# An RWKV-6 block pair on one Trainium2 core: the next tile's mixes go inside the recurrence, the constants are multiplied earlier, and the first tile projects R before V

## The chip, the cores and the metric

One core of one Trainium2 chip. The time is that of one launch of the program on the device, in microseconds (us). All data are fp32. In this text PE is TensorE, DVE is VectorE, ACT is ScalarE and POOL is GpSimd; they run side by side and meet at semaphores.

## The reference

Two RWKV-6 layers, one after the other, on x of 2 x 512 x 512 (batch, time, channels). A layer is:

```python
xa = ln(x);  sx = shifted(xa) - xa                 # shifted by one time step
t  = tanh((xa + sx * maa_x) @ maa_w1)              # 5 x 32 hidden values
xw, xk, xv, xr, xg = xa + sx * (maa_f + t_f @ maa_w2_f)
w = exp(-exp(time_decay + tanh(xw @ td_w1) @ td_w2))
r, k, v = xr @ Wr.T, xk @ Wk.T, xv @ Wv.T;  g = silu(xg @ Wg.T)
# per head of 16 channels, per time step:
out = r . (u * k v + S);   S = k v + w * S
x = x + (groupnorm(out) * g) @ Wo.T
xc = ln(x);  sx2 = shifted(xc) - xc
x = x + sigmoid((xc + sx2*fr) @ Wfr.T) * (relu((xc + sx2*fk) @ Wfk.T)**2 @ Wfv.T)
```

## The kernel before

Time is cut into four tiles of T = 128 steps; with two layers there are eight tiles, n = 0 to 7, of both batches each. Every engine runs its own program, a list written out by hand: a part for the first tile (the prologue), `tile` for each n (in which m = n + 1 and p = n + 2 are the next tiles), and a last tile with code of its own. The order of the calls in `tile` on each engine is all the scheduling there is.

The recurrence over the 128 steps of a tile is done by levels of doubling. `scale_level(i)` on DVE multiplies half of R and half of K by decay products of level i, and `copy_halves(i)` on ACT copies the other halves. For short distances POOL multiplies R with K (`products`, 17 chunks of 512 columns), PE sums them over the channels of a head (`sum_pairs`, nine pairs of chunks, p = 0 to 8), and DVE multiplies the sums with V (`use_pairs`). For long distances PE forms K times V blocks (`state_products`, turns t = 0 to 15), DVE masks each one (line 1220), and PE applies R to them (`apply`). The last sum in PSUM buffer PO is closed by eight transposes at line 829. This stretch, from `state_products(0..3)` to line 829, is called the recurrence below; the stretch with the nine `sum_pairs` is called the pair stage. In between lie the group norm, the output projection Wo (line 576), the second layer norm and the feed-forward parts (Wfk at line 567, Wfr at 576, Wfv at 585).

Within iteration n the program also prepares tile m:

- `difference_a` on DVE (lines 993, 994, 999): the shifted difference SX of XA and the input of `hidden`; `weight_a` of ACT has written XA, from the transposes `turn_a` of PE.
- `hidden` on PE (609, 612), `hidden_tanh` on ACT (371, 373), then for each of W, K, V a `mix` on PE (625) that `scale_mix` on DVE reads (1019), and for R and G `mix_r_g` in two steps (639) with `scale_mix_half` (1032). POOL adds XA to each scaled mix (`add_mix`, 274).
- `decay_hidden` (649) and `decay` (661) for w, `project` (567) for K, V, R and G, and copies of ACT out of PSUM: `take_k`, `take_v`, `take_r`, `take_gate`, `take_decay`.

Before the change, `difference_a`, `hidden`, and the mixes W and K of tile p = n + 2 stand in the pair stage of iteration n; mix V of tile m and three of the four column groups of K stand in the recurrence of iteration n. `scale_level(0)` and `(1)` stand in front of the uses of the pairs, and each `scale_level` ends with a multiplication of the decay constants for the next level (line 1061, from 512 columns at level 0 to 8 at level 6).

The weights of layer 1 are loaded by SyncE behind the last use of those of layer 0, each behind a semaphore of its projection.

Of the kernel before, what the change touches and what calls it, by code (L numbers as in the profile page):

```python
# [30 lines left out]
VEC_FIRST, VEC_LAYER, VEC_TILE = 66, 12, 74  # L31
# [5 lines left out]
def build(nc, x_in, vec_in, maa1_in, maa2_in, dec1_in, dec2_in, sq_in, st_in, const_in, out):  # L37
# [6 lines left out]
    with ctx:  # L44
# [118 lines left out]
        ADD_W_AT = 16  # L163

        MIX_AFTER_MASK = {9: F_V}
        MIX_DONE = {F_W: 2, F_K: 4, F_V: 6, F_R: 9, F_G: 10}
        NKEY = 3
# [14 lines left out]
        def heads_of(t, b):  # L182
            return t.rearrange("p (g b h) -> p g b h", g=G, b=B)[:, :, b, :]

# [84 lines left out]
        def _(pool):  # L269
# [40 lines left out]
            def last_products(m, p, lp):  # L310

                products(m, True, AHEAD, ADD_W_AT)
                if lp is not None:
                    add_mix(p, F_W)
                products(m, True, ADD_W_AT, NCH)

                pool.wait_ge(s["scaled"], (m + 1) * LEVELS)

            def tile(n, l, tau, ln, lp, opens, t0p):
# [6 lines left out]
                for f in (F_V, F_R, F_G):  # L326
                    add_mix(m, f)

                if ln is not None:
                    first_products(m, True, 0, AHEAD, p + 1 if lp is not None else m + 1)  # L330
                    last_products(m, p, lp)
# [3 lines left out]
                if lp is not None:  # L335
                    add_mix(p, F_K)
# [4 lines left out]
            last_products(0, 1, 0)  # L341
            add_mix(1, F_K)
# [4 lines left out]
        def _(act):  # L347
# [5 lines left out]
            def weight_a(m, l):  # L353

                act.wait_ge(s["turned_a"], m + 1)
                for g in range(G):
                    last = nc.scalar.activation(XA[:, g, :, 1:T + 1], PM[:, g * BT:(g + 1) * BT].rearrange("p (b t) -> p b t", b=B), ACT.Identity,
                                                scale=VEC[:, l, V_LN1W, g:g + 1], bias=VEC[:, l, V_LN1B, g:g + 1])
# [17 lines left out]
            def decay_hidden_tanh(m):  # L376
                act.wait_ge(s["dhid_ready"], m + 1)
                nc.scalar.activation(DTH[:, :], PM[:, 0:T], ACT.Tanh).then_inc(s["dhid_tanh"], 1)
# [19 lines left out]
            def take_r(m):  # L398
                act.wait_ge(s["r_ready"], m + 1)
                nc.scalar.activation(RB[0][:, :], PM[:, :], ACT.Copy).then_inc(s["r_copied"], 1)  # L400
# [76 lines left out]
            def tile(n, l, tau, ln, lp, opens, t0p):  # L477
# [7 lines left out]
                for j in range(1, len(ORDER)):  # L485
                    take_kt(n, j)
                if nxt:
                    decay_hidden_tanh(m)

# [3 lines left out]
                if nxt:  # L493
                    take_k(m)
# [4 lines left out]
                if nxt:  # L499
                    take_decay(m, ln)  # L500
# [6 lines left out]
                if nxt:  # L507
                    take_v(m)
                deviations(n + 3, 0, 2 * B if lp is not None else B)
# [3 lines left out]
                weight_c(n, l)  # L513
# [5 lines left out]
                if nxt:  # L519
                    take_gate(m)  # L520
                ffn = KTS[1]
# [4 lines left out]
                if nxt:  # L526
                    copy_halves(m, 2)
                act.wait_ge(s["fr_ready"], (n + 1) * B)
                nc.scalar.activation(FGATE, PM[:, :], ACT.Sigmoid).then_inc(s["fr_gate"], 1)
                if nxt:  # L530
                    take_vt(m)
                    copy_halves(m, 3)
                if lp is not None:
                    hidden_tanh(p)

            act.wait_ge(s["const_loaded"], 32)
# [4 lines left out]
            decay_hidden_tanh(0)  # L541
            take_k(0)
            take_decay(0, 0)
            take_v(0)
            take_r(0)
            copy_halves(0, 0)
            take_gate(0)
            deviations(2, B, 2 * B)
            copy_halves(0, 1)
            act.wait_ge(s["mixed"], NF)  # L550
            weight_a(1, 0)
            copy_halves(0, 2)
            take_vt(0)
            copy_halves(0, 3)
            hidden_tanh(1)
# [4 lines left out]
        def _(pe):  # L560
            HALVES = (range(0, G // 2), range(G // 2, G))

# [35 lines left out]
            def turn_a(m):  # L598
                to_channels(m, lambda g: PM[:, g * BT:(g + 1) * BT], flat(SQ), s["normed_a"], s["turned_a"])

            def turn_c(n):
                to_channels(n, lambda g: EX[g // 2][:, g % 2 * BT:(g % 2 + 1) * BT], flat(XM), s["normed_c"], s["turned_c"])
# [40 lines left out]
            def decay_hidden(m):  # L643
                pe.wait_ge(s["mixed"], m * NF + F_W + 1)
                pe.wait_ge(s["mix_scaled"], m * 2 * NF + 2 * F_V + 1)
                x = MX[MXBUF[F_W]]
                for g in range(G):
                    for b in range(B):
                        last = nc.tensor.matmul(PM[b * DD:(b + 1) * DD, 0:T], DEC1[:, g, :], x[:, g, b, :], start=(g == 0), stop=(g == G - 1))
# [78 lines left out]
            def key_columns(m, l, groups):  # L728
                pe.wait_ge(s["kt_copied"], m * 2 * len(ORDER))
                project(m, l, F_K, "Wk", PT, "k_ready", groups)  # L730
# [9 lines left out]
            def last_tile(n, l):  # L740

                pe.wait_ge(s["kv_masked"], (n + 1) * NTURN)
                for b in range(B):
                    pe.wait_ge(s["gnormed"], n + 1 + b)
# [3 lines left out]
                pe.wait_ge(s["gcentred"], n + B)  # L748
                for b in range(B):
# [23 lines left out]
            def tile(n, l, tau, ln, lp, opens, t0p):  # L773
# [3 lines left out]
                if nxt:  # L777
                    pe.wait_ge(s["mix_scaled"], m * 2 * NF + MIX_DONE[F_K])
                else:
                    pe.wait_ge(s["ffn_gated"], n * B)  # L780
# [28 lines left out]
                if nxt:  # L809
                    decay_hidden(m)  # L810
# [3 lines left out]
                if nxt:  # L814
                    key_columns(m, ln, (0,))
# [4 lines left out]
                if nxt:  # L820
                    key_columns(m, ln, (1,))
                apply(n, (14, 15))
                if nxt:
                    key_columns(m, ln, (2,))
# [611 lines left out]
```

## Time and profile before

| | |
|---|---|
| time, median of 3 runs | 979.99 us (977.44 to 981.22) |
| time of the profiled execution | 977.61 us |
| its span, first to last instruction | 975.8 us |
| PE busy | 885.7 us, 91% of the span |
| DVE busy | 650.4 us, 67% |
| mean granted TensorE clock | 0.938 |

Rows of a timeline give: start, length, engine, line, operation, what it writes and reads, count; in square brackets the idle time of that engine in front of it, and what ended it. A matmul's length includes its passage through the array, so that lengths of neighbours overlap; work is better read from start to start. The granted clock of TensorE is a share of 2.4 GHz: 1.00 is 2.4 GHz and 0.50 is 1.2 GHz.

### The profile page before, as it was taken

The page shows a single profiled execution, that of the slowest core. Times are in us where ns is not written, and L with a number is a line of the kernel's source. Part 1 is how long each engine was busy: PE and PEld are TensorE (multiplying, and loading weights), DVE is VectorE, ACT ScalarE, POOL GpSimd, SP SyncE. Part 2 cuts the span into 40 slices and gives each one's busy share as a digit, 9 for nine tenths or more (in the row PEclk, how much of TensorE's full clock was granted, in tenths as well). Part 3 has the DMA queues.
Part 4 walks back from the last instruction along what each step waited for, and adds up shares of the span by engine and source line. Part 5 has one row for each costly group of instructions (what it writes and reads, how often), then busy time and mean ns, then how long its engine had stood idle before and what let it go on. Part 6 is the DMA issues. An engine that isn't in the chain of part 4 may idle for free. (4 is left out here: it accounts for less than half of the span.)

```text
span 975.8 us, 15239 instructions
## 1 busy us (share of the span) xinstructions
PE 885.7 (91%) x5920; PEld 611.2 (63%) x5920; DVE 650.4 (67%) x1170; ACT 312.1 (32%) x506; POOL 295.4 (30%) x195
## 2 busy tenths in 40 slices
PE   3985899999999999999999999998999999997768
PEld 2672487746866488655866478654877468753635
DVE  3427954888458874788468974688448894479561
ACT  2043214342244314332145313541144322442122
POOL 0424411442025331353015431254115420353000
PEclk9696599999999899998999999998999899998979
DMA  9300000000000002300001110000000000000000
GB/s 342 145 1 0 1 2 1 1 1 0 0 0 0 0 3 87 130 1 1 1 26 62 44 45 1 1 1 23 0 0 0 0 23 1 1 1 22 2 0 22
DMA packets 5076, 24.13 MB, mean 25 GB/s; under 512 B 608, under 2 KB 1248, under 8 KB 2848
## 3 DMA queue, kind: packets, MB, share of 16 engines
q1 hardware_dynamic: 5024, 23.41, 6.5%
q8 instruction: 36, 0.59, 0.2%
q14 instruction: 16, 0.13, 0.0%
HBM read 21.31 MB, written 2.10 MB: 24 GB/s over the span
## 5 line engine op out<-in xcount | busy, mean ns | idle before, releaser
L306 POOL TENSOR_TENSOR PR<-RB,KB 128x512 f32<-128x512 f32 x80 | 97.5, 1230 | 110.3 <-PE EX L690 62.3
L274 POOL TENSOR_TENSOR MX<-MX,XA 128x1024 f32<-128x1024 f32 x32 | 69.3, 2175 | 203.4 <-DVE MX L1032 168.5
L690 PE MATMUL EX<-PR,CONST 64*64 64x512 f32 (+1 forms) x352 | 62.4, 629 | 15.7 <-issue 9.5
L300 POOL TENSOR_TENSOR PR<-RB,KB 128x512 f32<-128x512 f32 x16 | 37.8, 2379 | 124.8 <-DVE SQ L985 90.8
L1220 DVE TENSOR_TENSOR ST<-EX,CONST 128x512 f32<-128x512 f32 x64 | 41.9, 687 | 49.7 <-PE EX L702 49.4
L625 PE MATMUL PM<-TH,MAA 32*128 32x256 f32 x192 | 58.3, 456 | 10.8 <-DVE MX L1019 9.9
L585 PE MATMUL PO<-Wfv,KT 128*128 128x512 f32 x112 | 64.6, 717 | 0.0
L567 PE MATMUL PT<-MX,Wk 128*128 128x256 f32 x256 | 64.5, 398 | 0.0
L1080 DVE TENSOR_TENSOR QB<-EX,VB 128x512 f32<-128x512 f32 x56 | 38.5, 688 | 38.0 <-PE EX L690 37.9
L576 PE MATMUL PO<-Wo,XM 128*128 128x512 f32 x128 | 58.6, 611 | 2.2 <-DVE XM L1169 1.5
L306 POOL TENSOR_TENSOR XM<-RB,KB 128x512 f32<-128x512 f32 x40 | 47.2, 1189 | 42.6 <-PE EX L690 42.6
L567 PE MATMUL PT<-XC,Wv 128*128 128x256 f32 x256 | 59.4, 385 | 0.5
L625 PEld LDWEIGHTS PM<-TH,MAA 32*128 32x128 f32 x192 | 39.8, 217 | 31.9 <-DVE MX L1019 17.7
L1057 DVE TENSOR_TENSOR RB<-RB,WT 128x512 f32<-128x512 f32 x56 | 40.4, 721 | 27.3 <-ACT RB L400 22.4
L567 PE MATMUL PM<-MX,Wr 128*128 128x256 f32 x256 | 57.7, 379 | 0.0
L567 PE MATMUL PT<-MX,Wg 128*128 128x256 f32 x256 | 57.6, 379 | 0.0
L567 PEld LDWEIGHTS PT<-MX,Wk 128*128 128x128 f32 x256 | 47.3, 194 | 11.9 <-issue 5.6
L567 PEld LDWEIGHTS PM<-MX,Wr 128*128 128x128 f32 x256 | 48.1, 190 | 9.2 <-issue 3.3
L567 PEld LDWEIGHTS PT<-XC,Wv 128*128 128x128 f32 x256 | 47.3, 189 | 10.4 <-issue 3.5
L567 PE MATMUL PO<-MX,Wfk 128*128 128x256 f32 x224 | 52.1, 386 | 0.0
L382 ACT ACTIVATE KB<-PT 128x1024 f32<-128x1024 f32 x8 | 8.2, 1024 | 136.3 <-PE PT L567 136.3
L567 PEld LDWEIGHTS PT<-MX,Wg 128*128 128x128 f32 x256 | 47.6, 190 | 5.9
(177 smaller groups left out, 1822.1 us busy)
## 6 DMA issues: line engine op xcount, KB each, us to landing
Wk<-squares SPq DMA_DIRECT2D x2, 1024.0 KB, 7.7
Wv<-squares SPq DMA_DIRECT2D x2, 1024.0 KB, 9.5
Wr<-squares SPq DMA_DIRECT2D x2, 1024.0 KB, 8.1
Wg<-squares SPq DMA_DIRECT2D x2, 1024.0 KB, 9.1
Wo<-squares SPq DMA_DIRECT2D x2, 1024.0 KB, 11.5
Wfk<-squares SPq DMA_DIRECT2D x2, 1024.0 KB, 12.3
Wfr<-squares SPq DMA_DIRECT2D x2, 1024.0 KB, 13.3
Wfv<-squares SPq DMA_DIRECT2D x2, 1024.0 KB, 14.3
```

Source lines behind the costliest of these rows:

```text
L274: nc.gpsimd.tensor_tensor(mx[:, :, :, :], mx[:, :, :, :], XA[:, :, :, 1:T + 1], ALU.add).then_inc(s["mixed"], 1)
L300: nc.gpsimd.tensor_tensor(o[:, :], RB[0][:, k0:k0 + nb], KB[0][:, k0:k0 + nb], ALU.mult).then_inc(s["product_ready"], 1)
L306: nc.gpsimd.tensor_tensor(o[:, :].rearrange("p (k t s) -> p k t s", t=h, s=h), r.unsqueeze(3).broadcast_to(shape), k.unsqueeze(2).broadcas ...
L382: nc.scalar.activation(KB[0][:, :], PT[:, :], ACT.Copy).then_inc(s["k_copied"], 1)
L567: last = nc.tensor.matmul(out_ps[:, go * BT:(go + 1) * BT], w[:, gi, go * P:(go + 1) * P], rhs[:, gi, :, :], start=(gi == 0), stop=(gi == ...
L576: last = nc.tensor.matmul(out_ps[:, b * E:(b + 1) * E], lhs[:, g, b, :], w[:, g, :], start=(g == 0), stop=(g == G - 1))
L585: last = nc.tensor.matmul(PO[:, b * E:(b + 1) * E], KTS[1][:, g * BT + b * T:g * BT + (b + 1) * T], W["Wfv"][:, g, :], start=(g == 0), sto ...
L625: last = nc.tensor.matmul(PM[:, g * BT:(g + 1) * BT], w2[:, g * P:(g + 1) * P], th, start=True, stop=True)
L690: last = nc.tensor.matmul(EX[h][to:to + 64, j * BT:j * BT + wide], heads, PR[BUFFER[PAIRS[p][h]]][rows, lo_col:lo_col + wide], start=True, ...
L1057: step(nc.vector.tensor_tensor(halves(RB[(i + 1) % 4][:, :], h)[1], halves(RB[i % 4][:, :], h)[1], wl.unsqueeze(2).broadcast_to([P, nk, h] ...
L1080: nc.vector.tensor_tensor(QBS[j].rearrange("p (k t s) -> p k t s", t=h, s=h), EX[j][:, :].rearrange("p (k t s) -> p k t s", t=h, s=h), val ...
L1220: nc.vector.tensor_tensor(masked, KV_BANKS[t].rearrange("p (c j) -> p c j", c=C // 2), hmask[h], ALU.mult).then_inc(s["kv_masked"], 1)
```

## The change

In `tile`, on all engines:

- `difference_a` of tile m stands behind the mask of turn 7, and the scaling of the mixes W, K and V behind the masks of turns 11, 13 and 15 (`MIX_AFTER_MASK`). On PE `hidden` and the mixes W, K, V of tile m stand in the recurrence of iteration n; K's projection is in one piece behind it. The pair stage keeps none of these.
- On PE the gate's projection G is cut into column groups (0, 1), (2), (3), with pair sums between them, and pair sums stand between the two halves of Wfr. `gate(n, 0)` follows the use of pair 7.
- R's and G's second half-scalings stand behind the gating of the group norm; behind them a new `scale_weights` multiplies all seven levels of decay constants in a chain, and level 0 of K. `scale_level` is left with R (and from level 1 on K), and level 0 stands behind both `toward` calls of the feed-forward input.
- ACT: `hidden_tanh` stands in front of the last `take_kt`; `take_k`, `take_decay`, `take_v`, `take_r` are later by one place each; `copy_halves(2)` and `(3)` stand on both sides of `take_gate`.
- POOL adds all five mixes in a row, in front of the products.
- In the prologue: `start_layer` behind the first normalisation, a square root of ACT at the very start, R's projection (into PO) in front of V's, no mixes of tile 1; `keep_busy`, matmuls whose result is not used, in several places, and in the last tile too.

```diff
-        MIX_AFTER_MASK = {9: F_V}
+        MIX_AFTER_MASK = {11: F_W, 13: F_K, 15: F_V}
...
+            def keep_busy(bank, count):
+                for _ in range(count):
+                    nc.tensor.matmul(bank, IDENT, CONST[:, 0:2 * P], start=True, stop=True)
...
@@ PE, tile
-                    mix(m, F_V)
+                    hidden(m, ln)
                 state_products(n, (10, 11))
                 turn_k(n, 3)
-                    decay_hidden(m)
+                    mix(m, F_W)
                 apply(n, (10, 11))
                 state_products(n, (12, 13))
-                    key_columns(m, ln, (0,))
+                    mix(m, F_K)
                 state_products(n, (14, 15))
                 apply(n, (12, 13))
-                    key_columns(m, ln, (1,))
+                    decay_hidden(m)
+                    mix(m, F_V)
                 apply(n, (14, 15))
-                    key_columns(m, ln, (2,))
...
                     mix_r_g(m, 0)
-                    project(m, ln, F_K, "Wk", PT, "k_ready", range(NKEY, G))
+                    key(m, ln)
+                pe.wait_ge(s["gnormed"], n + 1)
                     decay(m)
                     project(m, ln, F_V, "Wv", PT, "v_ready", HALVES[0])
                     mix_r_g(m, 1)
-                    project(m, ln, F_V, "Wv", PT, "v_ready", HALVES[1])
-                pe.wait_ge(s["gnormed"], n + 1)
-                    project(m, ln, F_R, "Wr", PM, "r_ready", HALVES[0])
                 by_rows(PO, XM, W["Wo"], s["wo_ready"])
-                    project(m, ln, F_R, "Wr", PM, "r_ready", HALVES[1])
+                    project(m, ln, F_V, "Wv", PT, "v_ready", HALVES[1])
+                    project(m, ln, F_R, "Wr", PM, "r_ready", HALVES[0])
                 turn_c(n)
+                    project(m, ln, F_R, "Wr", PM, "r_ready", HALVES[1])
-                    project(m, ln, F_G, "Wg", PT, "g_ready", HALVES[0])
+                    project(m, ln, F_G, "Wg", PT, "g_ready", (0, 1))
                     turn_a(p)
-                    project(m, ln, F_G, "Wg", PT, "g_ready", HALVES[1])
                     sum_pairs(m, 0, 1)
+                    project(m, ln, F_G, "Wg", PT, "g_ready", (2,))
+                    sum_pairs(m, 1, 2)
+                    project(m, ln, F_G, "Wg", PT, "g_ready", (3,))
+                    sum_pairs(m, 2, 3)
...
-                    hidden(p, lp)
-                        mix(p, F_W)
-                        mix(p, F_K)
...
@@ DVE
+            def scale_weights(n):
+                dve.wait_ge(s["decay_done"], n + 1)
+                for i in range(LEVELS):
+                    wl, wr = pairs(wt(i))
+                    chain(nc.vector.tensor_tensor(wt(i + 1), wl, wr, ALU.mult))
+                dve.wait_ge(s["k_copied"], n + 1)
+                step(scale_key(0))
...
+                    if nxt and t == QUADS - 1:
+                        difference_a(m, ln)
...
@@ PE, prologue
             decay(0)
+            turn_a(1, channels_in_ex)
+            project(0, 0, F_R, "Wr", PO, "r_ready")
             project(0, 0, F_V, "Wv", PT, "v_ready")
-            project(0, 0, F_R, "Wr", PM, "r_ready")
-            project(0, 0, F_G, "Wg", PT, "g_ready")
-            turn_a(1)
-            sum_pairs(0, 0, 3)
-            hidden(1, 0)
-            mix(1, F_W)
-            mix(1, F_K)
+            sum_pairs(0, 0, 1)
+            project(0, 0, F_G, "Wg", PT, "g_ready", (0, 1))
...
@@ PE, last tile: before its waits
+                    keep_busy(PM[:, 0:2 * P], 12 * (1 - b))
+                keep_busy(PM[:, 0:2 * P], 3)
+                    keep_busy(PM[:, 0:2 * P], 4 * b)
+                keep_busy(PM[:, 0:2 * P], 3)
```

## Rows read from the trace of the kernel before

**Rows 1.** The page's first part: busy time of each engine.

```profile
PE 885.7 (91%) x5920; PEld 611.2 (63%) x5920; DVE 650.4 (67%) x1170; ACT 312.1 (32%) x506; POOL 295.4 (30%) x195
```

**Rows 2.** PE timeline: the carry product of tiles 0, 6 and 7.

```profile
120.68 2.20 PE L787 MATMUL PO<-STATE,RB 128*128 128x128 f32 x16
...
790.27 2.05 PE L787 MATMUL PO<-STATE,RB 128*128 128x128 f32 x16
...
898.01 2.05 PE L787 MATMUL PO<-STATE,RB 128*128 128x128 f32 x16
```

**Rows 3.** PE timeline from tile 1's group norm to tile 2's recurrence.

```profile
289.35 1.06 PE L595 MATMUL EX<-CONST,XM 128*128 128x128 f32 x8 [1.05 <-DVE XM L985]
...
320.51 1.99 PE L625 MATMUL PM<-TH,MAA 32*128 32x256 f32 x8
...
325.00 3.02 PE L625 MATMUL PM<-TH,MAA 32*128 32x256 f32 x8 [1.49 <-DVE MX L1019]
327.95 3.78 PE L585 MATMUL PO<-Wfv,KT 128*128 128x512 f32 x4
...
333.14 1.98 PE L585 MATMUL PO<-Wfv,KT 128*128 128x512 f32 x4
...
346.51 0.38 PE L702 MATMUL EX<-VT,SQ 32*128 32x128 f32 x2 [1.62 <-DVE ST L1220]
```

**Rows 4.** DVE timeline: a group norm, a `difference_a`, a `scale_mix`, two late masks.

```profile
260.97 1.23 DVE L1244 TENSOR_REDUCE RD<-PO 128x64 f32<-128x1024 f32 x1 [7.37 <-PE PO L829]
...
268.46 1.23 DVE L1258 TENSOR_TENSOR XM<-XM,RD 128x1024 f32<-128x1024 f32 x1
...
311.52 0.17 DVE L993 COPY CARRYA<-XA 128x8 f32<-128x8 f32 x1
...
312.86 1.67 DVE L999 SCALAR_TENSOR_TENSOR MX<-SX,VEC,XA 128x256 f32<-128x256 f32 x4
...
324.07 1.66 DVE L1019 SCALAR_TENSOR_TENSOR MX<-PM,VEC,SX 128x256 f32<-128x256 f32 x4
...
360.71 1.29 DVE L1220 TENSOR_TENSOR ST<-EX,CONST 128x512 f32<-128x512 f32 x2 [2.24 <-PE EX L702]
```

**Rows 5.** DVE timeline: operations that run beside one of POOL.

```profile
64.52 0.69 DVE L1057 TENSOR_TENSOR RB<-RB,WT 128x512 f32<-128x512 f32 x1 [21.83 <-ACT RB L400]
65.13 1.77 DVE L1059 TENSOR_TENSOR KB<-KB,WT 128x512 f32<-128x512 f32 x1
...
294.26 3.81 DVE L999 SCALAR_TENSOR_TENSOR MX<-SX,VEC,XC 128x256 f32<-128x256 f32 x4
```

**Rows 6.** POOL timeline: the first two products of two tiles.

```profile
290.20 5.15 POOL L300 TENSOR_TENSOR PR<-RB,KB 128x512 f32<-128x512 f32 x2 [15.00 <-DVE SQ L985]
...
849.02 3.50 POOL L300 TENSOR_TENSOR PR<-RB,KB 128x512 f32<-128x512 f32 x2 [14.28 <-ACT RB L400]
```

**Rows 7.** PE timeline of the prologue.

```profile
37.45 0.79 PE L639 MATMUL EX<-TH,MAA 32*128 32x256 f32 x1 [1.75 <-DVE MX L1032]
...
39.45 8.67 PE L567 MATMUL PT<-MX,Wk 128*128 128x256 f32 x32
...
56.26 7.07 PE L567 MATMUL PM<-MX,Wr 128*128 128x256 f32 x32
...
74.36 1.94 PE L595 MATMUL PM<-CONST,SQ 128*128 128x128 f32 x8 [4.12 <-DVE SQ L985]
...
87.22 1.98 PE L690 MATMUL EX<-PR,CONST 64*64 64x512 f32 x8 [6.24 <-DVE RD L1077]
```

**Rows 8.** Windows of the prologue's end: length, busy time (and count) of PE, PEld, DVE, ACT, POOL, granted clock, DMA.

```profile
108.00:118.60 10.60, 7.99 (x33) 2.55 (x32) 10.42 (x20) 4.08 (x7) 1.18 (x2) 0.50 0.01 2
```

**Rows 9.** PE timeline of the last tile.

```profile
917.17 4.14 PE L717 MATMUL PO<-ST,RB 128*32 128x128 f32 x32
...
933.57 8.71 PE L576 MATMUL PO<-Wo,XM 128*128 128x512 f32 x16 [1.49 <-DVE XM L1169]
...
947.79 10.30 PE L762 MATMUL PM<-MX,Wfk 128*128 128x128 f32 x64 [1.95 <-DVE MX L1190]
```

More of the change, by code:

```diff
@@ L308, in products, with last_products @@
                                                 ALU.mult).then_inc(s["product_ready"], 1)
[L310 to L315, printed above, removed]
+            def last_products(m):
+                products(m, True, AHEAD, NCH)
                 pool.wait_ge(s["scaled"], (m + 1) * LEVELS)
@@ L325, in tile @@
                     return
-                for f in (F_V, F_R, F_G):
+                for f in range(NF):
                     add_mix(m, f)
@@ L485, in tile @@
                 for j in range(1, len(ORDER)):
+                    if nxt and j == 3:
+                        hidden_tanh(m)
                     take_kt(n, j)
@@ L507, in tile @@
                 if nxt:
+                    take_decay(m, ln)
+                deviations(n + 3, 0, 2 * B if lp is not None else B)
+                if nxt:
                     take_v(m)
-                deviations(n + 3, 0, 2 * B if lp is not None else B)
+                weight_c(n, l)
                 if nxt:
@@ L531, in tile @@
                     take_vt(m)
-                    copy_halves(m, 3)
-                if lp is not None:
-                    hidden_tanh(p)
+            act.wait_ge(s["tiles_done"], 1)
+            nc.scalar.activation(RSTD[:, 0:1], RD[:, 0:1], ACT.Sqrt)
             act.wait_ge(s["const_loaded"], 32)
@@ L848, in tile @@
                 if nxt:
-                    pe.wait_ge(s["decay_done"], m + 1)
-                    project(m, ln, F_R, "Wr", PM, "r_ready", HALVES[0])
+                    decay(m)
+                    pe.wait_ge(s["k_copied"], m + 1)
+                    project(m, ln, F_V, "Wv", PT, "v_ready", HALVES[0])
+                    mix_r_g(m, 1)
                 pe.wait_ge(s["gated"], n + 1)
@@ L1267, in tile @@
                 nc.vector.tensor_tensor(flat(XM), flat(XM), GT[:, :], ALU.mult).then_inc(s["gated"], 1)
-                if lp is not None:
-                    sums(A_ROWS, t0p)
+                if nxt:
+                    scale_mix_half(m, ln, F_R, 1)
+                    scale_mix_half(m, ln, F_G, 1)
+                    scale_weights(m)
                 for b in range(B):
@@ L1303, in tile @@
                 if nxt:
+                    dve.wait_ge(s["v_ready"], m + 1)
+                toward(XC, MX[1], l, V_FR, s["fr_in"])
+                if nxt:
+                    scale_level(m, 0)
                     scale_level(m, 1)
                     first_pairs(m, ln, 0, 1)
-                toward(XC, MX[1], l, V_FR, s["fr_in"])
                 if nxt:
                     first_pairs(m, ln, 1, 3)
-                if lp is not None:
-                    dve.wait_ge(s["fk_ready"], n + 1)
-                    difference_a(p, lp)
                 if nxt:
@@ L1338, in _ @@
             normalise(flat(SQ), A_ROWS, 0, s["normed_a"])
+            start_layer(0)
             difference_a(0, 0)
```

181 lines of the change are left out of this document (84 added, 97 removed).

## Prediction, made before the changed kernel was run

> **What bounds the kernel now.** The page's first part comes first: PE is busy for 885.7 of 975.8 us [rows 1]. No DMA appears late in the list of waits, so the question is PE's remaining 90 us and the stretches in which it is busy at the lower clock. The carry product, once per tile, cuts the span [rows 2]: 120.7 us before tile 0, six steps of (790.27 - 120.68) / 6 = 111.6 us, one of 107.7 us, and a last tile of 77.8 us. PE's timeline over one step shows that its program is dense except in three places [rows 3]: it waits 1.05 us for the normalised rows, 1.49 us for DVE in front of mix K, and 1.62 us for the first masks. After the second of them the same work costs more: mix K 3.02 us against 1.99 for mix W, four matmuls with Wfv 3.78 against 1.98. So TensorE is at its lower level, 1.2 GHz, in those rows. In the prologue PE waits 4.12 us in front of `turn_a(1)` and 6.24 us in front of the third pair sum [rows 7], and at its end DVE is the bound: 10.42 us busy in 10.60, PE at 0.50 of its clock [rows 8]. In short: steady tiles are bound by PE, the prologue by chains through DVE and POOL, the last tile by a serial chain.
>
> **The steady tile.** No PE work is added to it or taken away; it is moved. What goes, per step:
> - The wait in front of `turn_c`. Between Wo and the turn now stand half of V and half of R instead of half of R alone, about 3.5 us more cover against a wait of 1.05. Gain 1.05.
> - The wait in front of mix K, 1.49, and the lower level behind it, 1.03 + 1.80 = 2.83 [rows 3]. The pair stage has neither the mixes nor the 3 + 2 x 1.66 us of DVE work that belong to them [rows 4]; DVE then has some 39 us of work for 45 us of PE, by adding its rows there. Gain 4.3.
> - The wait for the first masks. Today DVE's last use of a pair starts 1.1 us after its sum, behind level 6 and the second gating. With less in its queue both are done before the sum ends, so I keep 0.5 of the 1.62. Gain 1.1.
>
> That is 6.5 us. What comes:
> - The first pair sum. R's last half now stands behind `turn_c`, so POOL's first two products start later in PE's program. From the end of R's projection PE has half of G and a turn in hand, 4.4 us. The products need ACT's copy of R, 1.0, and 3.50 to 5.15 us [rows 6]: a wait of 0.1 to 1.8. DVE runs `toward`, a two-input SBUF operation, at that time, which is the case of 5.15; I take 1.3.
> - The second sum waits for DVE's use of the first pair, and this now stands behind both `toward` calls and levels 0 and 1. Beside POOL `toward` took 3.81 us, otherwise 1.67 [rows 5, 4]. I take 0.5, bounds 0 and 2.
> - The recurrence. I laid its rows end to end from the masks of turns 4 to 7. `difference_a` takes 3.0 us [rows 4] and ends 0.4 us before PE reaches `hidden`; masks 8 and 9 end 0.1 us before `state_products(10, 11)`; `scale_mix`, 1.66 us in two halves, ends just as PE, busy with an `apply` and a `state_products`, wants the next mix. DVE had slack here: it waited 2.24 us for the late masks [rows 4]. POOL's addition of the W mix is done some 3 us ahead of `decay_hidden`. Hand-offs this tight will cost something: 0.6 in all, bounds 0 and 3.
> - K in one piece must cover the group norm. DVE's chain for it takes 268.46 + 1.23 - 260.97 = 8.7 us [rows 4], of which 1.0 is ACT's copy of K in front of the squaring, now moved behind it; 7.7 is left, and PE has 8.2 (`mix_r_g` and all of K). Nothing. If that cover fails it costs what K lacks, up to 1.
>
> ACT's moved copies have slack: `take_decay` ends some 7 us ahead of Wo's end, and only R's projection, half of V later, waits for it. `hidden_tanh` in front of the last `take_kt` costs 1.3 us of ACT while PE transposes. POOL's R and G additions precede its products by over 10 us. On SyncE the next layer's weights wait for the same projections as before, and `hidden` of tile 4 comes later than before: nothing.
>
> `scale_weights` takes seven steps of DVE out of the pair stage and puts them, with level 0 of K, between the half-scalings and the first residual sum: by halving sizes from 0.7 us an estimated 3.2. It runs beside POOL's two additions, and DVE's multiplication took 1.77 instead of 0.69 beside POOL [rows 5]; I allow 3 us more. PE does all of Wo, 7 us, meanwhile, so the last residual sum is up to 1 us late, and `turn_c` has 2.6 to spare. Charged nothing; uncovered it would be 3 per tile. The Trainium skill, SBUF — State Buffer, "Who interferes with whom", says that a DVE instruction with two SBUF inputs contends with a GpSimd instruction that reads SBUF, and names the wait of the loser as a whole instruction. By that rule one whole addition could hold the chain each time it starts first; the trace shows about 1 us per operation, and the sum keeps to that.
>
> Sum: 6.5 - 1.3 - 0.5 - 0.6 = 4.1 us per step, so 107.5. Six steps: 24.6. The seventh step had no mixes in its pair stage and gets tile 7's `hidden` and mixes W and K, but no `turn_a` (0.9): 107.5 - 0.9 = 106.6 against 107.7, gain 1.1.
>
> **The prologue.** `start_layer` behind the normalisation and the early table load bring everything forward by 2.0 us (bounds 0 and 2.5). The first half of K fills the wait of 1.75 us between the two steps of `mix_r_g` [rows 7], and the second step then runs at 2.4 GHz (1 us less): K ends at 43.1 instead of 48.1. Then decay 1.2, `turn_a(1)` 1.0 and R 7.07: R is there at 52.4 instead of 63.3. V follows until 59.5, by which time POOL has its products, so the first sum starts at 59.5 instead of 74.36 + 1.94 = 76.3. With G in between, the third starts at 66.4 instead of 87.22. From there to the carry product it took 33.5 us, bound by DVE [rows 8]; two `scale_mix` (3.3), the constants' steps (2.8 with their collisions) and some 2 us of waits fall away: 25.5. So 92.4 instead of 120.7, gain 28.3. Bounds: 18, if the early part stays put and the levels collide with POOL as in [rows 5], and 33, if `keep_busy` lifts the clock for the first mixes too. Of tile 1's `hidden` and mixes PE pays in tile 0's recurrence; that is in the 107.5.
>
> **The last tile.** Its chain is unchanged. `keep_busy` fills waits so that the level may not fall: Wo took 8.71 us where 16 such matmuls take 7.0 at 2.4 GHz, Wfk 10.30 [rows 9] where 64 of 128 columns take 7. At most 5; the long wait of the group norm is filled for 12 x 7.07 / 32 = 2.6 us only, so I take 3 (bounds 0 and 5). The slow `apply` in the recurrence, 4.14 [rows 9], stays.
>
> **Sum.** 24.6 + 1.1 + 28.3 + 3.0 = 57.0 us: span 975.8 - 57.0 = 918.8, its execution 977.6 - 57.0 = 920.6. The median lies 2.4 above the profiled execution: 923 us.
>
> **Rivals.**
> - *The clock at the new wait* (12 in 100). The wait in front of the first pair sum grows to 2 us and TensorE falls to 1.2 GHz behind it, as in front of mix K. For it: small sums follow. Against it: projections stand on both sides, and the wait of 1.62 us for the masks did not lower it. Price 0.7 + 2.8 a step, 3.5 x 7 = 25: 948.
> - *DVE bounds the recurrence* (15). The three hand-offs cost 3 us a step instead of 0.6. For it: margins of 0.1 and 0.4. Against it: DVE's 2.24 us of idle time. 2.4 x 7 = 17: 940.
> - *Slower than before* (5). A wait in the recurrence drops the level for the rest of it, as in the last tile: behind a wait in front of `state_products(14, 15)` the last two `apply` took 4.14 us [rows 9] instead of about 2. From `hidden` to line 829 lie 20 us of PE work; at half speed that is 20 x 7 = 140: 1063. It decides from 57 / 7 = 8 us a step. Full projections and mixes are dense there, so I think it improbable.
> - *The prologue gives only its lower bound* (13): 10 less, 933.
> - *Everything hides* (10): no new waits, prologue 33, tail 5: 57 + 17 + 5 + 2 = 81, 899.
> - Forecast 45.
>
> The range reaches from 905 to 948, by the cases around the forecast; what lies outside is the slow rival and the extremes of the last one and the first. A measurement of this kernel tells 0.5% (5 us) from no change; faster 0.93, same 0.02, slower 0.05.
>
> **What would show it.** Carry product of tile 0 near 92 us; steps of 107 to 108; no PE row in the pair stage at half speed; a wait of 1 to 2 us in front of the first pair sum (line 690, HEADU) that was not there; DVE in the recurrence without long idle time, PE idle under 1 us there; Wo in the last tile under 8.7. The forecast is wrong if steps stay above 110 or if PE shows the lower level behind `hidden`.

## The result, and the profile after

The changed kernel takes 929.27 us (median of 4 runs, 929.12 to 931.64) against 980.08 us before (977.44 to 981.22): a ratio of 0.949 with a 95% interval of 0.947 to 0.951, 5.1% faster. The forecast of 923 us is 6 us too low; the range of 905 to 948 holds the time. In the span it is further off: 918.8 us was forecast and 929.8 measured, 11 us more. It set the median 2.4 us above the profiled execution, and here the median lies 2.4 us below it, so luck hides nearly half of the error.

The profiled execution took 931.64 us, its span is 929.8 us. The page's first part, beside [rows 1]:

```profile
PE 877.6 (94%) x6016; PEld 617.3 (66%) x6016; DVE 682.1 (73%) x1170; ACT 312.6 (34%) x507; POOL 287.0 (31%) x195
```

PE has 96 rows more than before (the filling matmuls) and is busy for 8 us less, because its mean granted clock rose from 0.938 to 0.974. The carry product of tiles 0, 6 and 7 in PE's timeline, beside [rows 2]:

```profile
95.82 2.05 PE L786 MATMUL PO<-STATE,RB 128*128 128x128 f32 x16
...
747.89 2.05 PE L786 MATMUL PO<-STATE,RB 128*128 128x128 f32 x16
...
856.66 2.05 PE L786 MATMUL PO<-STATE,RB 128*128 128x128 f32 x16
```

| stretch | before | after | gain | forecast gain |
|---|---|---|---|---|
| to tile 0's carry product | 120.7 | 95.8 | 24.9 | 28.3 |
| six steps | 669.6 | 652.1 | 17.5 | 24.6 |
| seventh step | 107.7 | 108.8 | -1.0 | 1.1 |
| last tile | 77.8 | 73.1 | 4.7 | 3.0 |
| span | 975.8 | 929.8 | 46.0 | 57.0 |

So 11 us of the forecast are missing: 9 in the steps and 3 in the prologue, while the last tile gave 2 more than forecast. Two windows over whole steps show what a step looks like now. Columns: length, busy time (and count) of PE, PEld, DVE, ACT, POOL, granted clock, DMA share, GB/s.

```profile
313.85:422.63 108.78, 105.29 (x740) 73.93 (x736) 84.35 (x141) 37.90 (x61) 36.23 (x25) 0.98 0.15 49
640.51:747.89 107.38, 103.74 (x740) 72.93 (x736) 84.28 (x141) 37.90 (x61) 35.89 (x25) 1.00 0.01 5
```

The second is the only step of the seven at full clock; its 107.38 us lie beside the forecast's 107.5. The other six take 108.8 to 109.0. Before, PE waited in front of `turn_c`, mix K and the masks [rows 3]. PE's timeline of one step after the change:

```profile
228.86 1.99 PE L624 MATMUL PM<-TH,MAA 32*128 32x256 f32 x8
...
263.39 1.04 PE L594 MATMUL EX<-CONST,XM 128*128 128x128 f32 x8
...
272.14 1.09 PE L688 MATMUL EX<-PR,HEADU 64*64 64x256 f32 x16
273.16 1.99 PE L566 MATMUL PT<-MX,Wg 128*128 128x256 f32 x8
277.93 0.75 PE L688 MATMUL EX<-PR,CONST 64*64 64x256 f32 x8 [2.77 <-DVE OE L1091]
278.61 3.55 PE L566 MATMUL PT<-MX,Wg 128*128 128x256 f32 x8
...
302.68 1.88 PE L584 MATMUL PO<-Wfv,KT 128*128 128x512 f32 x4
...
316.78 0.38 PE L700 MATMUL EX<-VT,SQ 32*128 32x128 f32 x2 [0.88 <-DVE ST L1233]
```

`turn_c` (263.39), the mixes and Wfv have neither a wait nor a slow row; the masks' wait is 0.88 instead of 1.62. A new wait of 2.77 us stands in front of the second pair sum. In four of the seven steps, this one among them, TensorE is at 1.2 GHz behind it: the same eight rows of G take 1.99 us at 273.16 and 3.55 us at 278.61. DVE's timeline says who is late:

```profile
268.44 3.72 DVE L1003 SCALAR_TENSOR_TENSOR XC<-SX,VEC,XC 128x256 f32<-128x256 f32 x4
272.08 2.82 DVE L1073 TENSOR_TENSOR RB<-RB,WT 128x512 f32<-128x512 f32 x2
274.82 1.76 DVE L1044 TENSOR_TENSOR KB<-KB,WT 128x512 f32<-128x512 f32 x1
276.51 1.27 DVE L1091 TENSOR_TENSOR OE<-EX,VB 128x512 f32<-128x512 f32 x2
```

DVE has no idle time here. The first pair's use (276.51) is the fourth in the queue, behind the second `toward`, R of levels 0 and 1, and K of level 1. Meanwhile POOL runs its products:

```profile
269.15 2.72 POOL L300 TENSOR_TENSOR PR<-RB,KB 128x512 f32<-128x512 f32 x2 [13.84 <-ACT RB L395]
271.84 1.68 POOL L306 TENSOR_TENSOR PR<-RB,KB 128x512 f32<-128x512 f32 x1
274.33 3.39 POOL L306 TENSOR_TENSOR PR<-RB,KB 128x512 f32<-128x512 f32 x2 [0.81 <-DVE RB L1073]
```

The four DVE groups take 3.72, 2.82, 1.76 and 1.27 us. Undisturbed the first takes 1.67 [rows 4], and the next two 0.69 for each operation [rows 5], so 1.38 and 0.69. The last is not stretched although POOL's products run beside all of it: one of its inputs lies in PSUM. The Trainium skill, SBUF — State Buffer, "Who interferes with whom", states just that: a DVE instruction with at most one SBUF input, outside the 2-port perf modes, does not contend with GpSimd. By that rule the uses are free of POOL and everything in front of them is not; the trace agrees, 0.64 us per use against 1.41 and 1.76 per multiplication. It is not always DVE that is stretched: in the kernel before, three multiplications of DVE at 290.03 to 291.9 us took 0.69 us each beside POOL's first product, and POOL's two took 5.15 us [rows 6] instead of the 2.72 of now.

### The profile page after: what moved, and what is told of

Its sections match the earlier page's. It is cut to its first block, busy times and chain, and to the rows that moved or that the text cites. A ratio compares the mean times of both kernels' runs of the same rounds, so it can differ in the third digit from the quotient of the medians.

```text
span 929.8 us, 15416 instructions
## 1 busy us (share of the span) xinstructions
PE 877.6 (94%) x6016; PEld 617.3 (66%) x6016; DVE 682.1 (73%) x1170; ACT 312.6 (34%) x507; POOL 287.0 (31%) x195
## 4 chain that ended last, share of the span: by engine, by line
PE 85%; DVE 9%; issue 3%; ACT 1%; DMA 0%; POOL 0%; DVEq 0%; SPq 0%; ACTq 0%; POOLq 0%
PE PT L566 16%; PE EX L688 7%; PE PO L575 7%; PE PO L566 6%; PE EX L700 6%; PE PM L575 5%; PE PO L715 5%; PE PO L584 5%; PE PM L624 5%; PE PT L665 4%; PE PM L566 4%; PE EX L638 2%; PE PO L827 2%; PE PM L608 2%; DVE XC L1003 1%
## 5 line engine op out<-in xcount | busy, mean ns | idle before, releaser
L306 POOL TENSOR_TENSOR PR<-RB,KB 128x512 f32<-128x512 f32 x80 | 100.6, 1269 | 66.5 <-PE EX L688 34.2
L1073 DVE TENSOR_TENSOR RB<-RB,WT 128x512 f32<-128x512 f32 x56 | 51.5, 919 | 23.7 <-ACT KB L420 14.9
L566 PE MATMUL PT<-MX,Wg 128*128 128x256 f32 x256 | 66.2, 410 | 0.1
L419 ACT ACTIVATE RB<-RB 128x512 f32<-128x512 f32 x56 | 36.3, 648 | 69.5 <-DVE KB L1044 41.1
L566 PE MATMUL PT<-MX,Wk 128*128 128x256 f32 x256 | 59.4, 390 | 0.0
L300 POOL TENSOR_TENSOR PR<-RB,KB 128x512 f32<-128x512 f32 x16 | 22.8, 1442 | 106.7 <-ACT RB L395 106.7
L566 PEld LDWEIGHTS PO<-MX,Wfk 128*128 128x128 f32 x224 | 41.4, 190 | 17.3 <-issue 12.3
L584 PE MATMUL PO<-Wfv,KT 128*128 128x512 f32 x112 | 52.3, 599 | 0.0
L575 PE MATMUL PM<-Wfr,XC 128*128 128x512 f32 x112 | 51.8, 605 | 0.0
L624 PE MATMUL PM<-TH,MAA 32*128 32x256 f32 x192 | 50.4, 407 | 0.6 <-ACT TH L366 0.5
L566 PE MATMUL PM<-MX,Wr 128*128 128x256 f32 x224 | 50.6, 379 | 0.0
```

What stands on the lines that cost most here:

```text
L306: nc.gpsimd.tensor_tensor(o[:, :].rearrange("p (k t s) -> p k t s", t=h, s=h), r.unsqueeze(3).broadcast_to(shape), k.unsqueeze(2).broadcas ...
L566: last = nc.tensor.matmul(out_ps[:, go * BT:(go + 1) * BT], w[:, gi, go * P:(go + 1) * P], rhs[:, gi, :, :], start=(gi == 0), stop=(gi == ...
L575: last = nc.tensor.matmul(out_ps[:, b * E:(b + 1) * E], lhs[:, g, b, :], w[:, g, :], start=(g == 0), stop=(g == G - 1))
L584: last = nc.tensor.matmul(PO[:, b * E:(b + 1) * E], KTS[1][:, g * BT + b * T:g * BT + (b + 1) * T], W["Wfv"][:, g, :], start=(g == 0), sto ...
L624: last = nc.tensor.matmul(PM[:, g * BT:(g + 1) * BT], w2[:, g * P:(g + 1) * P], th, start=True, stop=True)
L1073: last = nc.vector.tensor_tensor(halves(RB[(i + 1) % 4][:, :], h)[1], halves(RB[i % 4][:, :], h)[1], wl.unsqueeze(2).broadcast_to([P, nk, ...
```

## Experiments

Each kernel is the changed one with a single edit unless said otherwise, timed with 4 runs beside the kernel before; ratios are to the kernel before, with 95% intervals. Its medians were 979.7 to 981.4 us.

### The changed kernel again

> The changed kernel itself, for a second profile and times beside the others. If TensorE's clock falls at fixed places, the steps repeat within 0.3 us (109.0, 109.0, 108.8, 108.9, 109.0, 107.4, 108.8); if its falls depend on the execution, single steps differ by 1.5 us or more and the time lies anywhere in 927 to 938.

928.92 us, ratio 0.948 (0.947 to 0.950). The seven steps are 109.53, 107.38, 108.76, 108.91, 109.01, 109.01 and 108.77 us. The step at full clock is now the second, not the sixth, with the same 107.38 us, here as a window:

```profile
205.70:313.08 107.38, 103.74 (x741) 72.92 (x737) 84.37 (x141) 37.91 (x61) 35.88 (x25) 1.00 0.00 0
```

The other six all have one stretch of some 4 us at 1.2 GHz, five behind the second pair sum and one (335 to 339 us) in the recurrence. So from the second step on a fall of the clock adds 1.4 to 1.6 us to a step, its work is otherwise constant, and in which steps it falls differs from execution to execution. The last tile has no fall in its recurrence here and takes 71.9 us instead of 73.1.

### The first pair's use ahead of level 1

```diff
                     scale_level(m, 0)
-                    scale_level(m, 1)
                     first_pairs(m, ln, 0, 1)
+                    scale_level(m, 1)
```

> The changed kernel waits 2.8 us in each step in front of the second pair sum, for DVE's use of the first pair, and the projection behind it runs at 1.2 GHz. Here that use stands ahead of level 1 on DVE. Theory A (the order on DVE behind the first pair is the cause): the use ends about 3 us earlier, just as PE arrives, the wait and the 1.6 us of low clock go, steps of 108.9 us become 104.5 to 105.5, the time 929 becomes 900 to 907. Rival B (DVE has no slack here, the wait moves to the third sum or to POOL's products of level 1): steps stay within 1 us of 108.9, the time at 922 to 929.

919.04 us (910.41 to 923.04), ratio 0.937 (0.931 to 0.943): 10 us less than the changed kernel. The mean granted clock was 0.991 in the run of 910.41 us and 0.970 in that of 923.04. PE at the sums:

```profile
271.49 0.66 PE L688 MATMUL EX<-PR,CONST 64*64 64x256 f32 x8 [0.25 <-DVE OE L1091]
272.08 1.99 PE L566 MATMUL PT<-MX,Wg 128*128 128x256 f32 x8
274.87 1.09 PE L688 MATMUL EX<-PR,CONST 64*64 64x512 f32 x8 [0.80 <-DVE RD L1094]
```

The wait falls from 2.77 to 0.25 (0.80 of it comes back at the third sum) and G keeps 2.4 GHz. Of the steps four have no fall of the clock and take 105.3 to 106.4 us; three have one, in the recurrence, and take 106.86, 108.90 and 112.16. Windows of one good step and of the fall in that long one:

```profile
200.91:306.64 105.73, 103.81 (x741) 72.95 (x737) 84.73 (x141) 38.01 (x61) 35.03 (x25) 1.00 0.00 0
...
644.00:664.00 20.00, 19.93 (x122) 16.20 (x119) 7.28 (x14) 0.28 (x1) 6.41 (x3) 0.66 0.00 0
```

PE does the same 103.8 us of work as in the quiet step above, with 1.9 us of idle time instead of 3.6. In the second window it is busy for 19.93 of 20 us and its clock is down to 0.66 on average. The place is the recurrence. In all, the low stretches of the steps are no shorter than in the changed kernel (some 24 us against 20), so this edit's 10 us are those of the wait: quiet steps lost 2.0 us each.

### The uses of pairs 0 and 1 ahead of level 1

```diff
                     scale_level(m, 0)
+                    first_pairs(m, ln, 0, 2)
                     scale_level(m, 1)
-                    first_pairs(m, ln, 0, 1)
...
-                    first_pairs(m, ln, 1, 3)
+                    first_pairs(m, ln, 2, 3)
```

> Level 1 on DVE stands behind the uses of pairs 0 and 1 both. With pair 0's use alone ahead of level 1 the median was 919.0, waits of 0.25 and 0.8 us were left in front of the second and third sums, and steps without a low clock took 105.4 us. Theory A (order on DVE, continued): the 0.8 us goes, level 1 no longer runs beside POOL's products, quiet steps take 104.4 to 104.8, time 905 to 915, with the spread that the clock makes. Rival B (level 1 is now late for POOL's products of level 2): a wait of 1 us or more in front of the fourth sum, quiet steps 105.4 or more, time 919 or more.

918.96 us (914.57 to 925.66), ratio 0.937 (0.933 to 0.941): the same as with one use moved. The wait at the third sum is gone. Instead every recurrence now has a fall of the clock, five short ones of some 4 us (steps of 106.3 to 107.2 us) and two of 14 us (steps of 111.4). PE's timeline in one of the long ones:

```profile
219.28 1.45 PE L624 MATMUL PM<-TH,MAA 32*128 32x256 f32 x6
220.80 3.06 PE L700 MATMUL EX<-VT,KT 64*128 64x128 f32 x16
223.79 1.92 PE L715 MATMUL PO<-ST,RB 128*32 128x128 f32 x16
225.64 1.98 PE L647 MATMUL PT<-MX,DEC 128*64 128x128 f32 x16
227.55 3.78 PE L624 MATMUL PM<-TH,MAA 32*128 32x256 f32 x8
231.25 3.68 PE L715 MATMUL PO<-ST,RB 128*64 128x128 f32 x16
```

None of these rows shows idle time. Mix V takes 3.78 us where it took 1.99 (228.86 above).

### The second `toward` behind the first use

```diff
-                toward(XC, MX[1], l, V_FR, s["fr_in"])
                 if nxt:
                     scale_level(m, 0)
                     scale_level(m, 1)
                     first_pairs(m, ln, 0, 1)
+                toward(XC, MX[1], l, V_FR, s["fr_in"])
```

> The second call of toward (Wfr's input) stands behind the use of the first pair, as in the kernel before; levels 0 and 1 stay ahead of it. Theory A (order on DVE): the wait in front of the second sum goes, but toward, 3.7 us beside POOL, now delays the use of the second pair, and the third sum waits 1 to 2 us: steps of 106 to 107.5, the time 910 to 920. Rival B (the collision of toward with POOL's products is the price wherever it stands): the same wait, moved by one sum, time 925 to 930. Rival C (nothing is lost behind it): 900 to 907.

934.47 us, ratio 0.953 (0.952 to 0.955): 5 us slower than the changed kernel, with two waits in a step:

```profile
277.22 1.09 PE L688 MATMUL EX<-PR,HEADU 64*64 64x256 f32 x16 [0.50 <-POOL PR L300]
...
285.19 1.82 PE L688 MATMUL EX<-PR,CONST 64*64 64x512 f32 x8 [2.44 <-DVE RD L1094]
```

The second sum, between the two, has no wait, and the third waits 2.44 us. The `toward` (4.54 us in this step, from 279.85) is owed before the third sum anyway, so the wait moved one sum along. The time is above all three expectations. The step shown has TensorE at 1.2 GHz behind the third sum; no other step has. But six of the seven have a fall in the recurrence, five of some 4 us (steps of 109.1 to 109.2 us) and one of 14 (115.7).

### Filling the wait

```diff
                     project(m, ln, F_G, "Wg", PT, "g_ready", (2,))
+                    keep_busy(PO[:, 0:2 * P], 5)
                     sum_pairs(m, 1, 2)
```

> Five unused 256-column matmuls (2.2 us at 2.4 GHz) into a free bank in front of the second pair sum of each step; the wait for DVE stays. Theory A (the wait lowers TensorE's clock for the projection behind it): the projection's third group takes 2.0 instead of 3.6 us, steps lose 1.6 us, the time is about 918. Rival B (the low level has another cause, or falls all the same): 929 or more. Rival C (the filler itself delays the sum): above 931.

937.32 us, ratio 0.957 (0.955 to 0.959): 8 us slower than the changed kernel. Two views of it, PE's timeline at the second sum, and a window of the recurrence:

```profile
279.16 2.32 PE L560 MATMUL PO<-CONST 128*128 128x256 f32 x10
282.09 0.66 PE L688 MATMUL EX<-PR,CONST 64*64 64x256 f32 x8 [0.61 <-DVE OE L1092]
```

```profile
222.00:238.00 16.00, 15.94 (x85) 12.88 (x84) 5.06 (x11) 0.28 (x1) 4.74 (x3) 0.57 0.00 0
```

The fill works where it stands: four steps take 107.2 to 108.1 us and no sum is followed by slow rows. But the recurrence fell to 1.2 GHz for 7 to 14 us in three of the seven steps, which then take 110.6 to 113.8 us. The falls at the sum were prevented, and longer ones came elsewhere.

### Without any filling matmuls

```diff
-                for _ in range(count):
+                for _ in range(0):
```

> All keep_busy matmuls are left out. Theory A: they are what shortened the last tile from 77.8 to 73.1 us (Wo 7.1 instead of 8.7, Wfk 7.5 instead of 10.3), and in the prologue they cost about as much as they give, since the four in front of the last pair sum end 2 us behind DVE: carry product of tile 0 at 94 to 97 us, last tile 77 to 78, time 932 to 935. Rival B (they also hold up the early prologue's clock, which the R projection needs): carry product past 99, time 937 or more. Rival C (no effect at all): 929.

937.79 us, ratio 0.956 (0.953 to 0.959), 8.5 us slower than the changed kernel. Tile 0's carry product stands at 96.24 us instead of 95.82; it was at 96.17 in the second execution of the changed kernel, and at 93.6 to 94.6 in the four versions above, whose prologue is the same. So one execution can't tell what the fills of the prologue give; if anything, it is up to 2.6 us. The last tile takes 77.2 us instead of 73.1, and the steps are 1.1 us longer in all; some 3 us of the difference of the medians stay unexplained. Its rows without fills, and then the same rows of the changed kernel:

```profile
890.62 2.01 PE L745 MATMUL EX<-CONST,XM 128*128 128x128 f32 x8 [6.76 <-DVE XM L1178]
894.12 9.13 PE L575 MATMUL PO<-Wo,XM 128*128 128x512 f32 x16 [1.49 <-DVE XM L1182]
...
908.76 8.88 PE L764 MATMUL PM<-MX,Wfk 128*128 128x128 f32 x64 [1.95 <-DVE MX L1203]
```

```profile
875.83 4.50 PE L715 MATMUL PO<-ST,RB 128*32 128x128 f32 x32
...
882.15 5.35 PE L560 MATMUL PM<-CONST 128*128 128x256 f32 x24
...
891.97 7.13 PE L575 MATMUL PO<-Wo,XM 128*128 128x512 f32 x16
...
904.62 7.50 PE L764 MATMUL PM<-MX,Wfk 128*128 128x128 f32 x64 [0.66 <-DVE MX L1203]
```

So nearly all of the last tile's gain, 4.1 of 4.7 us, is the fills. The slow `apply` (4.50) stays in this execution, as forecast; in the second execution of the changed kernel the same two sets of rows took 1.07 us each (at 871.16 and 876.67), so it is a fall that comes and goes.

### The constants back in the levels

The chain of seven multiplications in `scale_weights` is taken out, and each `scale_level` again ends with its own.

> The decay constants are multiplied at the end of each level again, the rest of the change stays. Theory A (DVE is on PE's path only between toward and the use of the first pair): the wait of 2.8 us in front of the second sum grows by the constants of levels 0 and 1, 1.1 us alone and up to 2.9 beside POOL; steps 110 to 112, time 938 to 950. The same work between the half-scalings and the residual sum then costs nothing in the changed kernel. Rival B (the chain there does cost, as it took 5.6 us and delayed both residual sums): steps get shorter than 108.9 by up to 1, time 922 to 929. Rival C: hidden either way, 929.

955.39 us, ratio 0.976 (0.973 to 0.978): 26 us slower. PE at the second sum, and DVE in front of it:

```profile
285.59 1.13 PE L688 MATMUL EX<-PR,CONST 64*64 64x256 f32 x8 [4.77 <-DVE OE L1088]
286.65 2.99 PE L566 MATMUL PT<-MX,Wg 128*128 128x256 f32 x8
```

```profile
279.65 0.68 DVE L1075 TENSOR_TENSOR WT<-WT 128x512 f32<-128x512 f32 x1
...
281.07 1.77 DVE L1044 TENSOR_TENSOR KB<-KB,WT 128x512 f32<-128x512 f32 x1
282.76 1.48 DVE L1075 TENSOR_TENSOR WT<-WT 128x256 f32<-128x256 f32 x1
```

The two multiplications of WT are 0.68 and 1.48 us, and the wait grew from 2.77 to 4.77. That is 14 us in seven steps. The other 10 are the clock: it falls behind the second sum in all seven steps, and in three of them in the recurrence as well. The steps take 110.8 to 114.4 us: the mean of the first six, 112.1, is above the 111.6 of before, so the whole gain of the steps hangs on this part.

### V before R in the first tile

```diff
-            project(0, 0, F_R, "Wr", PO, "r_ready")
             pe.wait_ge(s["k_copied"], 1)
             project(0, 0, F_V, "Wv", PT, "v_ready")
+            project(0, 0, F_R, "Wr", PO, "r_ready")
```

> The first tile projects V before R again, the rest of the change stays. Theory A: R's copy comes 6.9 us later, the first sum then waits for POOL's products, which come at about 64.5 instead of 57.8, while PE would be there at 60: 4 to 5 us later carry product of tile 0 (100), time 933 to 935. Rival B (the chain on DVE from the third sum on has slack against it): carry product at 96 to 97, time 929 to 930.

939.48 us, ratio 0.959 (0.957 to 0.961). The carry product of tile 0 stands at 103.54 us, 7.7 later, which is the whole difference of the two profiled executions; the medians differ by 10.2.

```profile
65.11 1.98 PE L688 MATMUL EX<-PR,HEADU 64*64 64x256 f32 x16 [4.85 <-POOL PR L300]
```

The first sum waits 4.85 us for POOL, whose products need R, and runs at 1.2 GHz; with R first it stands at 60.05 without a wait.

### Two attempts at the recurrence

Both start from the version with both uses moved. In the first, the eight closing transposes of line 827 stand behind `apply(10, 11)`, in the middle of the recurrence, to break up its matmuls of 32 and 64 rows or columns; DVE's group norm then waits for the last two `apply` instead. In the second, three filling matmuls stand in front of mix K, behind a wait for ACT's copies out of their bank.

```diff
                 apply(n, (10, 11))
+                pe.wait_ge(s["pairs_joined"], n + 1)
+                for c in range(C):
+                    last = nc.tensor.matmul(PO[:, c * P:(c + 1) * P], OE[:, c * T:(c + 1) * T], IDENT,
+                                            start=False, stop=True, skip_group_check=True)
...
                 apply(n, (14, 15))
-                (the same lines)
```

```diff
                 state_products(n, (12, 13))
                 if nxt:
+                    pe.wait_ge(s["kt_copied"], (n + 1) * 2 * len(ORDER))
+                    keep_busy(PT[:, 0:2 * P], 3)
                     mix(m, F_K)
```

> Uses of pairs 0 and 1 ahead of level 1 as before, and the eight transposes that close the recurrence (line 827, all 128 rows and columns of the array) stand behind apply(10, 11), between matmuls of 32 rows; DVE's group norm waits for the last apply instead. No PE work is added. Without them there the profile shows TensorE at 1.2 GHz in every recurrence, for 4 us in five steps and for 14 us in two, with PE never idle. Theory A (the dense run of matmuls on a part of the array lets the clock fall, and full ones in between keep it): the low stretches vanish or shorten, steps near 104.5, time 900 to 912. Rival B (what is executed doesn't matter): steps of 106.4 and 111.4 as before, time 915 to 925.

> Uses of pairs 0 and 1 ahead of level 1 as before, and three unused 256-column matmuls on the full array (1.3 us) in front of mix K in the recurrence. Theory A as in the run beside it: the low stretches go, steps of 104.5 + 1.3 = 105.8, time 908 to 916. Rival B: no stretch goes, steps of 107.7 and 112.7, time 924 to 932.

922.82 us (0.940, 0.938 to 0.943) and 927.39 us (0.944, 0.939 to 0.949): neither is better than the 918.96 they start from. Windows of the first, a step without and a step with a fall:

```profile
199.11:304.04 104.93, 103.81 (x740) 72.96 (x736) 84.97 (x141) 38.01 (x61) 36.24 (x25) 1.00 0.00 0
304.04:416.88 112.84, 111.76 (x740) 78.75 (x736) 85.11 (x141) 38.03 (x61) 35.85 (x25) 0.92 0.15 48
```

Four steps take 104.93 to 105.6 us, three take 111.2 to 112.8, with falls of 14 to 17 us. The second's steps take 106.8 us (four) or 108.3 to 108.4 us (three). Its falls in the recurrence are fewer and short, three of some 4 us against five of 4 and two of 14, but the three fills cost 1.3 us in every step (an estimate, 3 x 0.44), which is about what they save.

## Why the prediction was right, and where it was wrong

**The prologue** came by the way forecast: K ends at 42.7 (forecast 43.1), R at 53.0 (52.4), the first sum stands at 60.05 (59.5) and the third at 67.4 (66.4). From there to the carry product it took 28.4 us instead of 25.5, and 24.9 us of gain stand against 28.3. (The forecast's own 66.4 and 25.5 make 91.9 and not the 92.4 that it used, and its terms for K, 2.0, 1.75 and 1, make 4.75 of the 5.0 that it took.) Of the 28.4 us, 1.7 go with the clock: in the version with one use moved, whose prologue is the same, the stretch took 26.7. In the changed kernel TensorE was at 1.2 GHz for some 7 us there, in front of the last sum, and in that version it was not. The same fill is slow in the changed kernel (first) and not in that version:

```profile
89.68 3.78 PE L560 MATMUL PM<-CONST 128*128 128x256 f32 x8
```

```profile
89.15 1.99 PE L560 MATMUL PM<-CONST 128*128 128x256 f32 x8
```

Behind the slow fill DVE waits 0.94 us for the last sum. For the other 1.2 us three multiplications of DVE in that stretch (75.78, 76.97 and 84.91) come into question, which took 1.27, 1.55 and 1.55 us beside POOL's products instead of 0.69; no run tests it. The order of R and V alone is worth 7.7 us of the gain by experiment.

**The steady step at full clock** was forecast at 107.5 and is 107.38, but not by the forecast's terms:

| term, us per step | forecast | measured |
|---|---|---|
| `turn_c` | gain 1.05 | 1.05 |
| mix K and the clock behind it | gain 4.3 | 4.3 |
| first masks | gain 1.1 | 0.7 (1.62 to 0.88) |
| first pair sum | cost 1.3 | 0 (0.79 in the seventh step alone) |
| second pair sum | cost 0.5 (0 to 2) | 2.77 |
| recurrence hand-offs, and all that the other lines miss, by difference | cost 0.6 | gain of 0.9 |

The error in the second sum is hidden by those in the first and in the rest, so that the sum of 107.5 is met by luck. The second sum was mis-sized since the bound of 2 counted one collision, that of `toward`; the three multiplications behind it ran beside POOL as well, at 1.41, 1.41 and 1.76 us instead of 0.69, 2.5 us more. The evidence was in [rows 5]. POOL's first two products took 2.72 us where I had 3.50 to 5.15, which freed the first sum.

**The clock behind the new wait** is the failed step. I had a rival of this name at 12 in 100, at the first sum, with 3.5 us a step, and charged nothing to the forecast. In the profiled execution it happened at the second sum in four of the seven steps; two others had a fall in the recurrence instead. Six falls at some 1.5 us are 9 of the 11 us by which the span lies above its forecast; four of them, 6 us, stand behind the wait. That belonged in the sum, not among the rivals. The cause of these four is shown by three experiments: with the wait cut to 0.25 us, or filled to 0.61, no sum was followed by slow rows, and with the wait at 4.77 all seven were. The 10 us that the moved use was worth are another matter: they are the wait itself, since the falls then came in the recurrence. Of the forecast's signs, steps of 107 to 108 us and a pair stage without rows at half speed did not come true, nor did the wait in front of the first sum.

**DVE bounds the recurrence** did not happen: in the steps no row of PE there waits over 1 us, and `hidden` has no idle time before it. **The slow recurrence**, which I put at 5 in 100 with a stretch of 20 us at half speed, exists in a weak form and by another way: not behind a wait, but with PE busy throughout, for some 4 us in two of the changed kernel's tiles (117 to 122 and 769 to 774 us), and for up to 17 us in versions with fewer waits. In the first of the two this `apply` takes 1.86 us, where the same rows of the next recurrence (226.84) take 1.07:

```profile
117.84 1.86 PE L715 MATMUL PO<-ST,RB 128*32 128x128 f32 x16
```

It stands 12 us behind the start of `hidden` (105.81), and the lower level behind `hidden` was one of the two signs by which the forecast called itself wrong. So by its own words it missed here, in two tiles of seven. The kernel before has no such fall in the recurrence of its seven steps. The price is 1.5 to 8 us a step where it comes, not 20. It came in every step only with both uses moved.

**`scale_weights`** at nothing held. The chain takes 2.38 us in the prologue, where POOL is idle, and 5.63 beside POOL's additions:

```profile
48.26 2.38 DVE L1052 TENSOR_TENSOR WT<-WT 128x512 f32<-128x512 f32 x7 [3.10 <-ACT WT L387]
...
251.19 5.63 DVE L1052 TENSOR_TENSOR WT<-WT 128x512 f32<-128x512 f32 x7
```

The forecast had an estimated 3.2 alone and allowed 3 more, so it had the sum. `turn_c` did not wait, and the constants' move is worth 26 us by the experiment: it shortens DVE's queue in front of the second sum, and with it the wait and the falls behind it. I had counted it only as hidden, and never asked what its absence gives at the sum.

**The last tile** gained 4.7 us where I took 3. The twelve fills last 5.35 us, not 2.6: I divided the time of a projection's rows by its count of rows, but an fp32 matmul of the program is two rows (twelve make x24).

**The best version** is the changed kernel with one or both uses ahead of level 1: 919 us, 1.1% below the changed kernel. Between the two orders the runs show no difference.

**What stays open** is what lets the clock fall in the recurrence. Counted over the seven steps of each profiled execution:

| version | wait at the sum, us | steps with a fall behind it | steps with a fall in the recurrence |
|---|---|---|---|
| constants back in the levels | 4.6 to 4.8 | 7 of 7 | 3 of 7 |
| changed kernel (twice), no fills, V before R | 2.6 to 2.8 | 17 of 28 | 7 of 28 |
| second `toward` behind the first use | 2.3 to 2.5, third sum | 1 of 7 | 6 of 7 |
| wait filled | 0.5 to 0.6 | 0 of 7 | 3 of 7 |
| first use ahead of level 1 | 0.2 to 0.3, third sum 0.5 to 0.8 | 0 of 7 | 3 of 7 |
| both uses ahead | 0.2 to 0.3 | 0 of 7 | 7 of 7 |
| and transposes earlier | 0.2 to 0.3 | 0 of 7 | 3 of 7 |
| and fill in front of mix K | 0.2 to 0.3 | 0 of 7 | 3 of 7 |

Full-array transposes in the middle of the recurrence did not stop the falls (three, of 14 to 17 us). A fill ahead of mix K went with fewer and shorter ones, at its own price. It looks as if a wait at the sums protects the recurrence, which would explain why the fill at the sum lost 8 us, but the version with the wait at the third sum speaks against it: six falls in spite of 2.4 us, and so do the three falls with the longest wait of all. One execution of each version, in a kernel whose falls move between executions, can't decide it.

## What to carry to other kernels

When a change moves work, write out the queue of the slower engine in front of each wait of the bounding engine, and price each instruction of it for whether POOL runs beside it and how many inputs it has in SBUF. A wait of 2.6 us and more on TensorE cost itself and, in more than half of the steps here, 1.5 us of slow rows behind it, so a forecast has to sum both. Once the waits are gone the clock is what is left to measure: compare steps at full clock with each other, and count the falls apart from them.

## What the hardware showed that was not expected

TensorE's granted clock went to 1.2 GHz in stretches in which PE had no idle time, such as 15.94 us busy in 16.00 at a mean of 0.57:

```profile
220.00:236.00 16.00, 15.94 (x84) 12.85 (x83) 5.27 (x12) 0.28 (x1) 4.95 (x3) 0.57 0.00 0
```

This is the version with both uses moved, over the rows shown with it. The same instructions ran at 1.00 in the changed kernel's tile 1. The Trainium skill, TensorE: Matmul & The Clock Gate, "HAM oscillation — how this bites in real kernels", tells falls of the clock as the result of waits between groups of matmuls. By that rule the version with the fewest waits would have the fewest falls; the trace disagrees, since it has one in every recurrence. At the pair sums and in the last tile the page's rule and the trace agree: a sum with a wait of 4.77 us was followed by slow rows in seven steps of seven, one with 0.25 us in none, and filling the waits took Wo from 9.13 to 7.13 us.
